# A decoder kernel on one Trainium2 core: GpSimd waits for eight added pairs before the first half's scatters

## The chip, the cores and the metric

The kernel runs on one core of one Trainium2 chip. The metric is the device time of one execution in microseconds (us). Five engines share the work: TensorE (PE, with PEld for its weight loads), VectorE (DVE), ScalarE (ACT), GpSimd (POOL) and SyncE (SP), which here only issues DMAs. They run their own instruction streams and meet at semaphores.

## The reference, cut to what matters

The program is a decoder of two layers on 64 sequences of 128 tokens with 128 features: each layer has self-attention, cross-attention and a feed-forward part, each followed by a residual sum and a layer norm. The change lies in the feed-forward part of the first layer, a mixture of experts:

```
gate_out = x @ gate_w                       # 8 experts, the best 2 of each token
out = sum over experts of swiglu(x, ew1[e], ew2[e], ew3[e]) * w[e]
out = out + swiglu(x, sw1, sw2, sw3)        # the shared expert, every token
x = layernorm(x + out)
```

## The kernel before, in words

The program is a row of blocks, one after the other; within a block every engine has its own list. The experts' block is `experts_sparse`. All 64 sequences lie in SBUF: `routed_x` holds the tokens as rows, `routed_xT` turned. The block has three parts.

First the routing: DVE finds the two experts of each token and the row ("slot") of a buffer in DRAM that it goes to. Its result is `idx`, signalled by `placed`.

Then two things side by side. The shared expert works on all tokens, two sequences (a pair) at a time, 32 pairs. For pair u, PE computes two products (L1911, signals `h_ps` and `hu_ps`), ACT takes a tanh of the first (L1991, `tanhed`), DVE forms the gated product (L2108 and L2113, `gated`), PE multiplies it by the third weight two pairs later (L1919, `out_ps`), and DVE adds the residual into `routed_xT` (L2118, `added`). Each engine writes out its first four pairs and runs the rest in a loop of four pairs a round (the `pipeline` helper, with `ring` = 4). SP stores each added pair (L1876). Meanwhile POOL scatters token rows to their slots with indirect DMAs, one for each sequence and choice (L2178). The tokens are cut in two halves of 32 sequences: the first half's 64 scatters (`scatter(0, n)`: 32 first choices, a wait and two small operations at L2174 and L2176, 32 second choices) are issued at once, as soon as `idx` is there.

Last the blocks: 144 blocks of 128 slots, each of one expert. SP loads a block (L1881), PE turns it and runs its products (L1949, L1952, L1961, L1969, L1976), ACT and DVE do the gating (L1999, L2003, L2007, L2012; L2127, L2132), and POOL scatters the rows to `results` (L2187). In this part POOL alternates these with the second half's 64 scatters (`scatter(1, b)`).

The order around the change is each engine's program order. SP issues all 32 stores, then waits for the first half's scatters (L1882), then loads blocks. PE leaves the shared expert only after all 32 pairs are added (L1930). POOL's result scatters stand behind the first half's scatters. The semaphore `added` is counted up by DVE at L2118, once for each pair.

Of the kernel before, what the change touches and what calls it, by code (L numbers as in the profile page):

```python
# [1772 lines left out]
def experts_sparse(K, D, tag, routed, nseq):  # L1773
# [16 lines left out]
    with ExitStack() as ctx:  # L1790
# [3 lines left out]
        def sem(name):  # L1794
            return K.sem(tag + name)
# [49 lines left out]
        h_ps, hu_ps, out_ps, tanhed, opened, gated, added = (sem(n) for n in (  # L1845
            "h_ps", "hu_ps", "out_ps", "tanhed", "opened", "gated", "added"))
# [19 lines left out]
        with nc.Block(no_gpsimd_drain=True) as block:  # L1866
            @block.sync
            def _(sp):
                sp.dma_start(route[:], D["c_route"]).then_inc(consts_in, 16)
                sp.dma_start(token[:], D["c_token"]).then_inc(consts_in, 16)  # L1870
                for t, name in enumerate(("t_gate", "t_up", "t_down")):
                    sp.dma_start(tern[t], D[name]).then_inc(late_in, 16)
                sp.dma_start(causal, D["c_causal"]).then_inc(late_in, 16)
                def store(u):
                    need(sp, added, u.done())
                    sp.dma_start(shared_rows[u.n][:, :, 2, :], of_pair(acc[:], u)).then_inc(shared_out, 16)  # L1876
                pipeline(sp, store, ring, pairs, 0, ring, pairs, pairs)

                def step(b):
                    need(sp, kept[b.slot], (b - deep).landed())  # L1880
                    sp.dma_start(xb[b.slot][:], slot_blocks[b.n]).then_inc(xb_in[b.slot], 16)  # L1881
                sp.wait_ge(scattered[0], 16 * nseq)  # L1882
                pipeline(sp, step, deep, nblocks, 0, deep, few, few)
                sp.wait_ge(scattered[1], 16 * nseq)
                pipeline(sp, step, deep, nblocks, few, few, nblocks, nblocks)
                sp.wait_ge(shared_out, 16 * pairs)
                for i in range(deep):
                    sp.wait_ge(kept[i], 16 * len(range(i, nblocks, deep)))
# [274 lines left out]
            @block.gpsimd  # L2163
            def _(pool):
                K.clear(pool)
                pool.wait_ge(placed, 4)
                pool.wait_ge(K.emptied, 16 * (nblocks // BLANKS))

                def scatter(h, n):
                    k, s = n // hseq, h * hseq + n % hseq  # L2170
                    if n == hseq:
                        there = slice(h * hseq, (h + 1) * hseq)
                        pool.wait_ge(scattered[h], 16 * hseq)
                        pool.tensor_scalar(x[:, there, P:P + 1].bitcast(U32), token[:, there].rearrange("p (s a) -> p s a", a=1),  # L2174
                                           1, None, ALU.add).then_inc(relabelled, 1)
                        pool.tensor_copy(x[:, there, P + 1:P + 2], p2[:, there, :]).then_inc(relabelled, 1)  # L2176
                        pool.wait_ge(relabelled, 2 * h + 2)
                    pool.indirect_dma_start(slots, bass.IndirectOffsetOnAxis(idx[k][:, s:s + 1], 0), x[:, s, :],  # L2178
                                            None).then_inc(scattered[h], 16)

                for n in range(nseq):
                    scatter(0, n)
                for b in range(nblocks):
                    if b < nseq:
                        scatter(1, b)
                    pool.wait_ge(ob_sb, b + 1)
                    pool.indirect_dma_start(results, bass.IndirectOffsetOnAxis(xb[b % deep][:, P:P + 1].bitcast(U32), 0),  # L2187
                                            ob[b % ring][:], None).then_inc(kept[b % deep], 16)
                for i in range(deep):
                    pool.wait_ge(kept[i], 16 * len(range(i, nblocks, deep)))  # L2190
                pool.dma_reset()
# [78 lines left out]
```

## Time and profile before

| | us |
|---|---|
| median of 3 runs | 2801.65 (2795.28 to 2804.2) |
| the profiled execution | 2807.06 |
| its span, first to last instruction | 2805.3 |

The shared expert's part lies at 1152 to 1312 us of the span, the blocks at 1312 to 1680. All views of the profile count us from the start of the span. An engine's idle time is given with what ended it: a line of another engine, a DMA, "issue" (the profile shows nothing that it waited for) or "remote" (a semaphore was counted up at that moment, but no instruction of the core that counts it up had ended then).

### The profile page before, as it was taken

Reading aid. Unit: us, or ns where it says so; the run is one execution under the profiler, and the core shown is the slowest. Engines: PE = TensorE matmul, PEld = TensorE weight load, DVE = VectorE, ACT = ScalarE, POOL = GpSimd, SP = SyncE. Lnnn points to the kernel's source line nnn. Section 1 sums busy time; section 2 is a strip of 40 time slices with the busy share of each in tenths; the row PEclk is TensorE's granted clock in tenths of the full one; section 3 lists DMA queues with packets and bytes.
Section 4 is the critical chain, followed back from the end, with each engine's and each line's share of the span. In section 5 each row is a group of like instructions: output and inputs, shape, how many; then the busy total and the mean of one; then the engine's idle time right before and its main releaser. Section 6 shows DMA issues by size and latency. Waiting matters only on the chain. (4 is left out here: it accounts for less than half of the span.)

```text
span 2805.3 us, 96096 instructions
## 1 busy us (share of the span) xinstructions
PE 2554.0 (91%) x29930; PEld 2038.5 (73%) x30057; DVE 1849.7 (66%) x5434; ACT 1728.6 (62%) x6375; POOL 1396.3 (50%) x2914
## 2 busy tenths in 40 slices
PE   7999999999999999448777989999999899999995
PEld 6888887677777776337555776888888688888884
DVE  3556554688888886325223445888888578888886
ACT  4666664455555554002334664888888688888873
POOL 2333332343433433440655445777777456666664
PEclk9999999999999999669978999999999999999997
DMA  5323232111111111112222221111111111111100
GB/s 154 102 81 89 78 108 62 36 51 45 50 47 47 50 45 30 56 48 55 64 60 62 66 62 49 52 50 50 50 50 48 34 30 33 31 29 32 30 27 11
DMA packets 270163, 151.39 MB, mean 54 GB/s; under 512 B 51777, under 2 KB 263745, under 8 KB 270017
## 3 DMA queue, kind: packets, MB, share of 16 engines
q1 hardware_dynamic: 261312, 131.57, 17.4%
q0 software_dynamic: 8704, 17.97, 1.8%
q8 instruction: 79, 1.29, 0.2%
q14 instruction: 68, 0.55, 0.1%
HBM read 92.52 MB, written 48.51 MB: 50 GB/s over the span
## 5 line engine op out<-in xcount | busy, mean ns | idle before, releaser
L1196 ACT ACTIVATE pr<-psS,small 128x128 f32<-128x128 f32 x1024 | 365.8, 383 | 94.4 <-DVE small L1267 91.9
L1638 DVE TENSOR_REDUCE small<-psS 128x2 f32<-128x496 f32 x512 | 321.2, 669 | 88.2 <-PE psS L1497 87.0
L1590 ACT ACTIVATE pr<-psT 120x512 f32<-120x512 f32 (+1 forms) x384 | 215.0, 595 | 138.8 <-PE psT L1493 123.9
L1481 PE MATMUL psT<-cross_Qm,cross_xf 32*120 32x512 f32 (+1 forms) x768 | 292.1, 641 | 0.5 <-ACT pr L1590 0.2
L2187 POOL DMA_INDIRECT results<-experts_ob,experts_xb x144 | 138.4, 961 | 233.6 <-ACT experts_ob L2007 217.9
L1196 ACT ACTIVATION_READ_ACCUMULATOR pr<-psS,small 128x1 f32 x1024 | 225.9, 221 | 0.0
L2127 DVE SCALAR_TENSOR_TENSOR experts_bgh<-experts_bth,psS 128x256 f32<-128x256 f32 x144 | 60.6, 421 | 232.3 <-ACT experts_bth L1999 146.9
L1486 PE MATMUL psS<-cross_xf,cross_Qm 32*128 32x248 f32 x1024 | 204.9, 423 | 1.1 <-DVE small L1638 0.8
L1267 DVE TENSOR_REDUCE small<-psS 128x8 f32<-128x1024 f32 x128 | 156.7, 1224 | 61.6 <-PE psS L1160 61.6
L963 POOL TENSOR_SCALAR pr<-pr,small 128x120 f32<-128x120 f32 x512 | 178.8, 366 | 19.3 <-DVE small L917 19.3
L821 ACT ACTIVATE pr<-psS,small 128x120 f32<-128x120 f32 x512 | 178.6, 389 | 5.0 <-DVE small L936 5.0
L1497 PE MATMUL psS<-cross_xf,cross_Qm 32*128 32x248 f32 x1024 | 177.9, 372 | 0.0
L489 ACT ACTIVATE pr<-pr,small 128x48 f32<-128x48 f32 x512 | 166.8, 331 | 3.7 <-DVE small L556 3.7
L1119 PE MATMUL psT<-ident,pr 128*128 128x128 f32 x1024 | 162.0, 281 | 0.2
L1160 PEld LDWEIGHTS psS<-self_qk,self_Qm 32*128 32x128 f32 x2048 | 125.8, 188 | 46.1 <-issue 46.1
L2178 POOL DMA_INDIRECT slots<-routed_x,experts_idx x128 | 123.2, 962 | 65.8 <-issue 38.4
L1160 PE MATMUL psS<-self_qk,self_Qm 32*128 32x128 f32 x2048 | 150.4, 286 | 0.0
L475 ACT COPY self_Y<-psW 128x512 f32<-128x512 f32 x128 | 68.7, 589 | 127.0 <-PE psW L460 127.0
L1481 PE MATMUL psS<-cross_Qm,cross_xf 32*120 32x512 f32 (+1 forms) x256 | 144.0, 642 | 0.0
L1512 PEld LDWEIGHTS psW<-pr,cross_Vx 120*32 120x32 f32 (+1 forms) x4096 | 104.1, 110 | 52.8 <-issue 51.9
L1512 PE MATMUL psW<-pr,cross_Vx 120*32 120x128 f32 (+1 forms) x4096 | 138.3, 276 | 0.6 <-ACT pr L1590 0.6
L1590 ACT ACTIVATE pr<-psS 120x512 f32<-120x512 f32 (+1 forms) x128 | 76.1, 595 | 99.0 <-PE psT L1493 99.0
(330 smaller groups left out, 7996.9 us busy)
## 6 DMA issues: line engine op xcount, KB each, us to landing
self_parts<-results SPq DMA_DIRECT2D x64, 192.0 KB, 2.4
slots<-blank SPq DMA_DIRECT2D x18, 520.0 KB
experts_xb<-slots SPq DMA_DIRECT2D x144, 65.0 KB
self_near<-in_x SPq DMA_DIRECT2D x128, 64.0 KB, 1.8
between<-self_xo SPq DMA_DIRECT2D x128, 64.0 KB, 1.6
cross_x<-between SPq DMA_DIRECT2D x128, 64.0 KB, 1.8
cross_res<-between SPq DMA_DIRECT2D x128, 64.0 KB, 1.8
self_x<-in_x SPq DMA_DIRECT2D x64, 64.0 KB, 1.8
```

The lines of the kernel that those rows point to most:

```text
L489: last = act.activation(head(pr[e.slot], h), head(pr[e.slot], h), ACT.Exp, bias=nmax[e.slot % 2][:, h:h + 1], accum_out=tot[e.slot][:, h:h ...
L821: last = act.activation(pr[b.slot][:, i * P:i * P + CTX], S0[:, i * P:i * P + CTX], ACT.Exp, bias=nmax[b.slot % 2][:, i:i + 1], accum_out= ...
L963: last = pool.tensor_scalar(pr[w.slot][:, i * P:i * P + CTX], pr[w.slot][:, i * P:i * P + CTX], inv[w.slot][:, i:i + 1], 1.0, ALU.mult, AL ...
L1119: last = pe.transpose(W[half][:, n * P:(n + 1) * P], pr[t.slot % 4][:, (4 * half + n) * P:(4 * half + n + 1) * P], K.ident[:])
L1160: last = pe.matmul(K.S[u.slot % 2][:, 512 * half + m * P:512 * half + (m + 1) * P], Qm[i.slot % 2][rows(g), m * P:(m + 1) * P], qk[i.slot] ...
L1196: last = act.activation(pr[e.slot % 4][:, cols], K.S[e.slot % 2][:, cols], ACT.Exp, bias=nmax[e.slot % 4][:, n:n + 1], accum_out=tot[k.slo ...
L1481: pe.matmul(to[0:size, :], xf[t.slot][rows(g), every][:, places[ck]], Qm[t.slot][rows(g), :], start=True, stop=False)
L1486: pe.matmul(to[:, 0:CTX + P], Qm[c.slot][rows(g), P * j0:P * j0 + P], xf[c.slot][rows(g), every], start=True, stop=True)
L1497: pe.matmul(to[:, 256:256 + CTX + P], Qm[c.slot][rows(g), P * j0 + P:P * j0 + 2 * P], xf[c.slot][rows(g), every], start=True, stop=True).t ...
L1512: last = pe.matmul(W1[rows(g), cols], Vx[t.slot][0:size, ck, g, 32 * j:32 * j + 32], PT[2 * ck + g // 2][0:size, 512 * (g % 2) + P * j:512 ...
L1590: act.activation(PT[k][0:sizes[ck], 512 * n:512 * n + 512], T[turn[2 * r + n]][0:sizes[ck], :], ACT.Exp).then_inc(exped, 1)
L1638: dve.tensor_reduce(nmax[c.slot % 2][:, J * sg[n] + j0:J * sg[n] + j0 + 2], src, AX.X, ALU.max, negate=True).then_inc(maxed, 1)
```

## The change

One wait is added ahead of the first half's 64 scatters. POOL waits there until DVE has counted `added` up to eight, that is until pairs 0 to 7 are added. Nothing else is changed.

```diff
                     pool.indirect_dma_start(slots, bass.IndirectOffsetOnAxis(idx[k][:, s:s + 1], 0), x[:, s, :],
                                             None).then_inc(scattered[h], 16)
 
+                pool.wait_ge(added, 8)
                 for n in range(nseq):
                     scatter(0, n)
                 for b in range(nblocks):
```

## Rows read from the trace of the kernel before

**Rows 1.** Windows: stretch, length, busy PE/PEld/DVE/ACT/POOL (count), clock, DMA share, GB/s.
```profile
1152.40:1312.30 159.90, 91.90 (x496) 81.34 (x496) 54.68 (x97) 17.80 (x30) 61.05 (x66) 0.74 0.17 52
1312.30:1680.00 367.70, 294.26 (x1566) 229.39 (x1567) 120.40 (x286) 177.86 (x570) 194.90 (x205) 0.91 0.23 63
```

**Rows 2.** Timeline of POOL: start, duration, line, operation, [idle before, what ended it].
```profile
1149.82 1.43 POOL L2178 DMA_INDIRECT slots<-routed_x,experts_idx  x1 [27.11 <-DVE routed_x L2093]
...
1189.42 0.96 POOL L2178 DMA_INDIRECT slots<-routed_x,experts_idx  x1 [0.30 <-issue]
1191.79 0.35 POOL L2174 TENSOR_SCALAR routed_x<-experts_token 128x32 uint32<-128x32 uint32 x1 [1.41 <-DMA slots<-routed_x,experts_idx]
...
1233.09 0.96 POOL L2178 DMA_INDIRECT slots<-routed_x,experts_idx  x1 [0.30 <-issue]
1322.84 0.96 POOL L2187 DMA_INDIRECT results<-experts_ob,experts_xb  x1 [88.79 <-ACT experts_ob L2007]
```

**Rows 3.** Timeline of DVE, the adds of the shared expert's pairs.
```profile
1158.18 0.42 DVE L2118 SCALAR_TENSOR_TENSOR routed_xT<-psW,routed_x 128x256 f32<-128x256 f32 x1
...
1235.06 0.42 DVE L2118 SCALAR_TENSOR_TENSOR routed_xT<-psW,routed_x 128x256 f32 x1
...
1243.33 0.42 DVE L2118 SCALAR_TENSOR_TENSOR routed_xT<-psW,routed_x 128x256 f32 x1
...
1254.31 0.42 DVE L2118 SCALAR_TENSOR_TENSOR routed_xT<-psW,routed_x 128x256 f32 x1
...
1306.71 0.42 DVE L2118 SCALAR_TENSOR_TENSOR routed_xT<-psW,routed_x 128x256 f32 x1
...
1311.06 0.42 DVE L2118 SCALAR_TENSOR_TENSOR routed_xT<-psW,routed_x 128x256 f32<-128x256 f32 x1 [0.98 <-PE psW L1919]
```

**Rows 4.** Timeline of ACT, the tanh of pairs 3 to 7.
```profile
1158.41 0.60 ACT L1991 ACTIVATE experts_th<-psS 128x512 f32<-128x512 f32 x1 [2.57 <-PE psS L1911]
1168.53 0.60 ACT L1991 ACTIVATE experts_th<-psS 128x512 f32<-128x512 f32 x1 [9.51 <-remote]
1201.47 0.60 ACT L1991 ACTIVATE experts_th<-psS 128x512 f32<-128x512 f32 x1 [32.35 <-remote]
1241.38 1.08 ACT L1991 ACTIVATE experts_th<-psS 128x512 f32<-128x512 f32 x2 [39.31 <-remote]
```

**Rows 5.** Timeline of PE, the first products of pairs 4, 5 and 6.
```profile
1159.89 1.89 PE L1911 MATMUL psS<-routed_xT,e 128*128 x8
...
1162.52 1.03 PE L1911 MATMUL psS<-routed_xT,e 128*128 x4
...
1170.11 2.07 PE L1911 MATMUL psS<-routed_xT,e 128*128 x4 [3.07 <-DVE experts_gh L2108]
```

**Rows 6.** Windows of the shared expert's part with and without scatters.
```profile
1160.00:1234.00 74.00, 13.49 (x53) 10.10 (x51) 3.42 (x6) 1.19 (x2) 55.24 (x60) 0.57 0.17 56
1250.00:1300.00 50.00, 50.00 (x308) 46.16 (x307) 32.58 (x58) 11.34 (x19) 0.00 (x0) 1.00 0.17 50
```

**Rows 7.** Timeline of SP's queue, the first loads of blocks.
```profile
1312.27 16.73 SPq L1881 DMA_DIRECT2D experts_xb<-slots  x10
```

**Rows 8.** Timeline of the blocks' part, one burst of POOL's scatters.
```profile
1405.56 0.96 POOL L2187 DMA_INDIRECT results<-experts_ob,experts_xb  x1 [2.34 <-ACT experts_ob L2007]
...
1410.59 0.38 PE L1961 MATMUL psS<-ident,experts_bgu 128*128 128x128 f32 x2
...
1414.36 0.37 ACT L2003 COPY experts_bguT<-psS 128x256 f32<-128x256 f32 x1 [1.13 <-remote]
```

**Rows 9.** Waits of 1312 to 1530 us: total us, times, longest.
```profile
ACT experts_bguT L2003 <- remote: 28.3, 14, 4.0
```

**Rows 10.** DMA queues of 1192 to 1235 us: packets, MB, share of 16 engines.
```profile
q0 software_dynamic: 1056, 2.20, 15.6%
q8 instruction: 1, 0.02, 0.2%
```

## The prediction

> **What bounds the kernel now.** I read the windows by stage first, then the timelines of POOL, DVE, ACT and PE through the shared expert's part, then the waits and the DMA queues. The windows send the reader to one place: from 1152.40 to 1312.30 us PE has work for 91.90 of 159.90 us [rows 1]. Inside it are two regimes [rows 6]. From 1160 to 1234 us PE is busy for 13.49 of 74 us and the granted clock averages 0.57 (from 1170 on it is the low one of the two levels, 1.2 GHz, after PE fell idle); from 1250 to 1300 PE is busy throughout at 1.00. In the first stretch POOL issues scatters back to back, in the second it issues nothing. The scatters run from 1149.82 to 1233.09+0.96=1234.05, 64 of them in 84.2 us with one pause before 1191.79 [rows 2].
>
> What stands in the first stretch is seen when PE's and ACT's timelines are laid side by side. PE issued the first product of pair 4 in its row at 1159.89, of pair 5 at 1162.52, of pair 6 at 1170.11 [rows 5]. ACT, which needs nothing else by then, takes pair 4 at 1168.53, pair 5 at 1201.47 and pair 6 at 1241.38, each time released by a "remote" count [rows 4]: PE's signals arrive some 7, 38 and 69 us after the matmuls by the profile. Pair 3's tanh at 1158.41 was still on time. PE's own starts follow DVE's signals at once (3.07 us idle, ended by DVE, at 1170.11). So it is PE's signals that are late while POOL scatters without a break, from about 9 us after its start on. DVE's adds show the price: pair 0 at 1158.18, pair 3 at 1235.06, pair 4 at 1243.33, then a steady row from pair 8 at 1254.31 to pair 28 at 1306.71, (1306.71-1254.31)/20=2.62 us a pair, and pair 31 at 1311.06 [rows 3]. The block loads start right behind, at 1312.27 [rows 7]; PE too passes on only after the last add. The last add sets the start of the blocks; the scatters are ready 78 us earlier.
>
> **The change part by part.** The added wait removes nothing and moves 64 scatters, the two small operations between them, and all that stands behind them on POOL.
>
> When eight pairs are added: pair 0 is added at 1158.18, before any signal is late. At 2.62 us a pair, pair 7's add ends at 1158.18+7x2.62+0.42=1176.9. POOL starts at 1177 instead of 1149.82, 27.2 us later, and ends its 64 scatters at 1177+84.2=1261.2; by the pause, where POOL waited 1.41 us for the landing [rows 2], they land by 1262.6. Behind the wait on POOL stand only these scatters and, from 1322.84 on, the blocks' results [rows 2]; SP asks for the scatters only when its stores are out, at 1312.27. The 27.2 us are hidden as long as the shared expert ends after 1262.6. The wait instruction itself is one count that POOL looks at once; it lies in the same cover. No DMA is added or taken; the stores, one for each add, move with the adds.
>
> What the shared expert gains or loses: without any late signal it would add pair 28 at 1158.18+28x2.62=1231.5 and pair 31 another 1311.06-1306.71=4.35 us later, at 1235.9. In the profile it is 1311.06: 75.2 us are lost. They are lost in the stretch from POOL's start to the add that follows its end, 1149.82 to 1243.33, 93.5 us long. So of 93.5 us only 18.3 counted as progress: some 9 before the first late signal and 9 worth, three or four pairs, that trickled through later. After the change this stretch lies from 1177 to 1270.5, with pairs 8 to 31 still to do. They are 24x2.62=63 us of work, so the stretch still lies wholly inside the shared expert, unless its progress is over three times what it was.
>
> The price of the scatters on a shared expert in its steady loop isn't in the trace; the bounds are:
> - no loss: the shared expert ends at 1235.9 and the scatters' landing at 1262.6 sets the blocks, 1312.27-1262.6=49.7 us gained;
> - the whole stretch lost: 1235.9+93.5=1329.4, 18.3 us more than 1311.06;
> - the same progress as before, 18.3 us: the last add at 1235.9+75.2=1311.1, nothing gained.
>
> The nearest rows are those of the blocks' part, where PE, ACT and DVE are in loops and POOL issues bursts of six indirect DMAs. In the burst that begins at 1405.56 the transposes of 1410.59 end at 1410.97 and ACT gets their signal at 1414.36, 3.4 us late and again "remote" [rows 8]. That is 5 us into the burst, in code that has been round its loop, and it happens 14 times on this line alone until 1530 [rows 9]. So late signals need no first pass through a loop; they come with POOL's unbroken scatters, here perhaps after 5 us rather than 9. With 5 the progress is 18.3-4=14.3 us and the last add comes 4 us later than now. I take the middle between 0 and 4: +2 us. The eight pairs that now run undisturbed ahead of the scatters are paid for by pairs that wait behind them: the loss only moves.
>
> Sum: blocks' start +2 us; the blocks themselves, their loads and POOL's second half keep their order, 0. The profiled execution is 2807.06, its span 2805.3 with 1.8 us around it; 2807.06+2=2809. The median of the runs is 5.4 us under the profiled one, so 2809-5.4=2804 us. From no change one can tell about 0.3%, 8.4 us.
>
> **The rivals.** First, the stall belongs to code that runs for the first time. For it: ACT's late pairs 4 to 6 and DVE's late pairs 3 to 5 lie at the entry and in the first round of the loop, which starts at pair 4, and nothing is late in later rounds. Eight adds put the scatters behind that round. Then the shared expert ends at or soon after 1235.9 and the scatters' landing at 1262.6 decides: 49.7 us less, 2807.06-49.7-5.4=2752; if the loop still slows to half its pace under the scatters, 24 pairs take 126 us at 5.24, of which 84 lie beside the scatters (16 pairs) and 8x2.62=21 behind them, the end comes at 1282 and the time is 2772. Against it: PE had issued the products in time and what came late was their count, the same lateness repeats in loops of the blocks' part, and the instruction queue has one packet beside 1056 of the scatters' from 1192 to 1235, with DMA engines 15.6% busy for these [rows 10]. The Trainium skill has a rule on this side, "Runtime: NRT & Kernel Launch", section "Instruction fetch mechanics": a taken branch to a page outside the two that are held waits for a DMA fetch. By that rule the loop entry would be what stalls and 2752 would be right; the trace shows no fetch that ends any of these waits.
>
> Second, on the slower side: the scatters now meet a full PE. Before, PE had little to do for the first 3 us of the scatters. If late signals begin after a certain amount of PE's work and not after a time, the 9 us of free progress shrink to a few, and if the trickle dries up too, up to all 18.3 us go. It decides from 8.4 us of lost progress on: of the 18.3, less than 9.9 remain. The time is then 2810 to 2820. For it: the 5 us of the blocks' part. Against it: two pauses, between and behind the two halves of the scatters, let signals through whatever the start is like.
>
> **How the numbers follow.** Forecast (the loss moves, -6 to +8 us, 2790 to 2810): 0.66. First-pass rival, 2752 to 2775: 0.18. Slower rival, 2810 to 2820: 0.16. The range 2790 to 2818 holds the forecast and most of the slower rival, and leaves the first out. Faster by over 0.3%: 0.18 and a bit of the forecast's edge, 0.20. Slower by over 0.3%: 0.16 and a bit, 0.18. Within: 0.62.
>
> **What would show it.** Right: POOL's first scatter near 1177, eight adds before it at 2.62 us; then, some 5 to 9 us later, "remote" waits of ACT at L1991 of 10 us and more, PE idle, the clock low again, until POOL's pause near 1218 and its end near 1261; the last add near 1311 and the first block load right behind it. Wrong: no such waits under the scatters, the last add before 1290 and block loads released by the scatters' landing near 1263 (first rival), or the last add behind 1320 (second). If pair 7's add comes much later than 1177, the loss is not the scatters' at all.

## The result and the profile after

The changed kernel takes 2807.77 us in the median of 20 runs (2804.11 to 2812.21), the kernel before 2802.19 us in the median of 20 runs (2795.28 to 2806.68). The ratio is 1.0019, with a 95% interval of 1.0013 to 1.0026: 5 to 6 us slower, inside the 0.3% that was called no change, and well inside the range of 2790 to 2818. The profiled execution took 2810.02 us, its span 2808.2.

POOL's timeline of the kernel after (start, duration, line, operation, idle before and what ended it), answering to [rows 2]:

```profile
1178.53 1.23 POOL L2178 DMA_INDIRECT slots<-routed_x,experts_idx  x1 [55.43 <-DVE routed_xT L2118]
...
1220.38 0.35 POOL L2174 TENSOR_SCALAR routed_x<-experts_token 128x32 uint32<-128x32 uint32 x1 [1.41 <-DMA slots<-routed_x,experts_idx]
...
1261.76 0.96 POOL L2178 DMA_INDIRECT slots<-routed_x,experts_idx  x1 [0.30 <-issue]
```

The wait works: POOL's first scatter is released by an add of DVE, 28.7 us later than before. From there the row has its old shape: 64 scatters in 1262.72-1178.53=84.2 us, with the one break of 1.41 us in the middle.

DVE's adds after (L2118), pairs 0, 7, 10, 11, 12, 13 and 31, answering to [rows 3], and ahead of two of them the gated products of pairs 12 and 15 (L2113). Each of these needs PE's second product of its pair and PE's third product of two pairs before:

```profile
1158.76 0.42 DVE L2118 SCALAR_TENSOR_TENSOR routed_xT<-psW,routed_x 128x256 f32<-128x256 f32 x1
...
1177.10 0.42 DVE L2118 SCALAR_TENSOR_TENSOR routed_xT<-psW,routed_x 128x256 f32 x1
...
1185.82 0.69 DVE L2113 TENSOR_TENSOR experts_gu<-experts_gh,psS 128x512 f32<-128x512 f32 x1 [1.79 <-remote]
1186.42 0.42 DVE L2118 SCALAR_TENSOR_TENSOR routed_xT<-psW,routed_x 128x256 f32 x1
...
1199.33 0.42 DVE L2118 SCALAR_TENSOR_TENSOR routed_xT<-psW,routed_x 128x256 f32 x1
...
1238.00 0.42 DVE L2118 SCALAR_TENSOR_TENSOR routed_xT<-psW,routed_x 128x256 f32 x1
...
1270.38 0.69 DVE L2113 TENSOR_TENSOR experts_gu<-experts_gh,psS 128x512 f32<-128x512 f32 x1 [20.49 <-remote]
1270.99 0.42 DVE L2118 SCALAR_TENSOR_TENSOR routed_xT<-psW,routed_x 128x256 f32 x1
...
1315.28 0.42 DVE L2118 SCALAR_TENSOR_TENSOR routed_xT<-psW,routed_x 128x256 f32<-128x256 f32 x1 [0.98 <-PE psW L1919]
```

Up to pair 9 the adds come every 2.62 us; pairs 11, 12 and 13 take 13, 39 and 33 us. ACT's tanh of pairs 12 to 17 in the same stretch, answering to [rows 4]:

```profile
1182.59 0.60 ACT L1991 ACTIVATE experts_th<-psS 128x512 f32<-128x512 f32 x1 [2.11 <-issue]
1188.77 0.60 ACT L1991 ACTIVATE experts_th<-psS 128x512 f32<-128x512 f32 x1 [5.58 <-PE psS L1911]
1207.81 0.60 ACT L1991 ACTIVATE experts_th<-psS 128x512 f32<-128x512 f32 x1 [18.44 <-issue]
1248.58 0.60 ACT L1991 ACTIVATE experts_th<-psS 128x512 f32<-128x512 f32 x1 [40.17 <-remote]
1270.43 1.08 ACT L1991 ACTIVATE experts_th<-psS 128x512 f32<-128x512 f32 x2 [21.26 <-remote]
```

And PE's own timeline there, the first and the second product of pair 15 at L1911 and the third product of pair 13 at L1919, answering to [rows 5]:

```profile
1190.24 1.13 PE L1911 MATMUL psS<-routed_xT,e 128*128 x4 [0.78 <-DVE experts_gh L2108]
1199.47 2.08 PE L1911 MATMUL psS<-routed_xT,e 128*128 x4 [8.10 <-DVE experts_gu L2113]
1201.34 1.92 PE L1919 MATMUL psW<-e,experts_gu 128*128 128x128 f32 x8
```

Laid side by side they show the lateness again: the first product of pair 15 is done at 1190.24+1.13=1191.37, and ACT starts on it at 1248.58, 57 us later; it had been idle for 40.17 us, since its tanh of pair 14, which was itself late. Pair 15's second product is done at 1199.47+2.08=1201.55 and pair 13's third at 1201.34+1.92=1203.26; DVE, idle for 20.49 us, starts the gated product that needs both at 1270.38, 67 us after the later one, and the add of pair 13 right behind it. PE itself answers DVE within 0.1 us: the gated product of pair 13 ends just before 1199.47. Signals to PE are on time, signals from PE are not. (The profile models the ends of matmuls, so it can't tell a late signal from a product that was itself late to be complete.) The matmuls at 1199.47 take 2.08 us instead of 1.13: PE has idled, and the granted clock has fallen to the lower of its two levels, 1.2 GHz (0.50 from 1199 to 1238 us).

The windows of the kernel after (columns as in [rows 1]): the stretch of [rows 1], and the row of scatters once signals are late:

```profile
1152.40:1312.30 159.90, 89.99 (x477) 79.64 (x478) 53.07 (x94) 17.81 (x30) 63.33 (x67) 0.73 0.16 50
1187.00:1262.00 75.00, 15.29 (x52) 11.38 (x50) 4.11 (x7) 1.79 (x3) 55.96 (x61) 0.56 0.17 56
```

PE's busy time in the whole stretch is 89.99 us against 91.90: the hole is nearly as large as before and has moved. PE works 15.29 of 75 us at a clock of 0.56, as it did 13.49 of 74 us from 1160 on [rows 6]. SP's first block loads, and ACT's waits in the blocks' part (1316 to 1534 us: total us, times, longest), answering to [rows 7, 9]:

```profile
1316.49 13.27 SPq L1881 DMA_DIRECT2D experts_xb<-slots  x9
```

```profile
ACT experts_bguT L2003 <- remote: 35.2, 14, 4.3
```

The blocks start 1316.49-1312.27=4.2 us later, right behind the last add as before. Until the end of the span 2.9 of these 4.2 us are left; the late signals inside the blocks are there in both kernels.

### The profile page after: what moved, and what is told of

It reads as the page before. It is cut to its first block and busy times, and to the rows that moved or that the text cites. A ratio compares the mean times of both kernels' runs of the same rounds, so it can differ in the third digit from the quotient of the medians.

```text
span 2808.2 us, 96096 instructions
## 1 busy us (share of the span) xinstructions
PE 2555.4 (91%) x29930; PEld 2038.6 (73%) x30057; DVE 1850.8 (66%) x5434; ACT 1730.2 (62%) x6375; POOL 1401.0 (50%) x2914
```

## The experiments

For each run one number tells most: the time from the first add to the last. Without any late signal it is 77.7 us (31 pairs; the first experiment). What a kernel needs beyond that is called lost here; before loses 152.9-77.7=75.2 us and after 156.5-77.7=78.8 us. This number and the first block load are those of one profiled execution; the ratios are to runs of before made beside each run.

| run | median, us | ratio to before (95%) | lost, us | first block load, us |
|---|---|---|---|---|
| before (trace) | 2802.19 | | 75.2 | 1312.27 |
| after (trace) | 2807.77 | 1.0019 (1.0013 to 1.0026) | 78.8 | 1316.49 |
| wait32 | 2814.43 | 1.0038 (1.0021 to 1.0056) | 0 | 1321.69 |
| pause2 | 2768.04 | 0.9883 (0.9858 to 0.9909) | 0.1 | 1272.71 |
| pause4 | 2744.72 | 0.9800 (0.9772 to 0.9828) | 0.7 | 1257.05 |
| pause6 | 2741.02 | 0.9796 (0.9779 to 0.9812) | 16.2 | 1251.40 |
| pause8 | 2763.49 | 0.9877 (0.9861 to 0.9894) | 40.5 | 1277.20 |
| pause4_wait8 | 2769.64 | 0.9901 (0.9885 to 0.9918) | 1.1 | 1284.21 |
| inflight2 | 2782.08 | 0.9953 (0.9930 to 0.9976) | 44.9 | 1279.54 |
| gap1 | 2779.80, one run | | 53.8 | 1289.87 |
| gap3 | 2745.51, one run | | 0.2 | 1252.40 |
| sp_plain | 2729.47, one run | | 0.3 | 1235.53 |
| pool_work | 2728.38, one run | | 0.3 | 1234.90 |
| pool_plain | 2726.30, one run | | 0.1 | 1236.16 |

The last three leave out the placing of the first half's tokens, and gap1 to pool_plain are single runs; before ran at 2793 to 2806 us beside them.

**All scatters behind the shared expert (wait32).**

```diff
-                pool.wait_ge(added, 8)
+                pool.wait_ge(added, pairs)
```

> The wait is for all 32 added pairs instead of eight, so no scatter runs beside the shared expert. Theory (the loss comes with the first half's scatters and only moves with them): the shared expert runs undisturbed, its last add comes near 1236 us, the 64 scatters follow from 1237 to 1321 us, the first block load near 1323, some 11 us later than in the kernel before: 2802+11=2813 us. Rival (the shared expert stalls for a reason of its own, code that runs for the first time or its stores): pairs 3 to 6 stay late without any scatter, the last add comes behind 1270 and the time is 2840 us or more.

The last add, the first scatter and the first block load of this run:

```profile
1236.02 0.42 DVE L2118 SCALAR_TENSOR_TENSOR routed_xT<-psW,routed_x 128x256 f32<-128x256 f32 x1 [0.98 <-PE psW L1919]
```

```profile
1237.45 1.23 POOL L2178 DMA_INDIRECT slots<-routed_x,experts_idx  x1 [114.43 <-DVE routed_xT L2118]
```

```profile
1321.69 17.14 SPq L1881 DMA_DIRECT2D experts_xb<-slots  x10
```

With nothing on POOL the shared expert ends at 1236.4, as the prediction worked out from the pace (1235.9). Then 84 us of scatters stand alone, and the blocks start 9.4 us later than before. So before pays in full for its overlap: side by side the two cost 162.4 us from the first scatter to the first load, one after the other only 9 us more. This alone doesn't say what it is in the scatters that stops PE's signals.

**A pause in the row of scatters (pause4, pause2, pause8, pause6).** Here the change's wait for added pairs is absent. GpSimd starts at once, as before, and after every 4th scatter waits until all so far have landed; likewise for the others.

```diff
                 for n in range(nseq):
                     scatter(0, n)
+                    if n % 4 == 3:
+                        pool.wait_ge(scattered[0], 16 * (n + 1))
```

> No wait for added pairs; after every fourth scatter of the first half POOL waits until all that it has issued have landed. Theory (PE's signals are let through when POOL's scatters have landed, so their lateness grows only within a burst): bursts of 5 us with pauses of 1.4 us, the scatters end near 1149.8+84.2+15x1.4=1255 us, the shared expert loses at most 2.4 us a burst and ends at 1240 to 1275, the first block load comes at 1258 to 1277 instead of 1312 us: 2750 to 2767 us. Rival (each scatter costs PE a fixed share, 75.2 us over 64, pause or not): the last add stays near 1311 and the time at 2802 us.

> As the one with a pause after every fourth scatter, but after every second. Theory: the scatters end near 1149.8+84.2+31x1.4=1277 us, the shared expert is hardly late and ends at 1236 to 1250, the landing sets the first block load near 1279: 2769 us, slower than with pauses after four unless that one still loses more than 1.5 us a burst. Rival (fixed price of a scatter): 2802 us, the last add near 1311.

pause4's first pause on POOL, its window of 1160 to 1230 us, and all of ACT's waits for late first products from 1150 to 1290 us:

```profile
1158.54 0.96 POOL L2178 DMA_INDIRECT slots<-routed_x,experts_idx  x1 [1.77 <-DMA slots<-routed_x,experts_idx]
```

```profile
1160.00:1230.00 70.00, 70.00 (x425) 64.42 (x425) 44.26 (x80) 15.53 (x26) 41.58 (x45) 0.99 0.30 90
```

```profile
ACT experts_th L1991 <- remote: 4.1, 1, 4.1
```

PE is busy for all 70 us at a clock of 0.99, under the same scatters; ACT's late waits fall from 81.2 us in the kernel before to 4.1 us. Now the scatters are last: they end with the 16th pause at 1257, and the blocks start there. The time is 5 us under the 2750 to 2767 expected, because the 2.4 us a row that were allowed for didn't come. In pause2 no signal is late, but 32 pauses put the scatters' end at 1272.7. Its loops go through their first pass beside the scatters and keep the pace of 2.62 us, so the first pass isn't the cause.

> The kernel before, with GpSimd waiting after every 8th of the first half's 64 scatters until that scatter has landed (8 scatters take some 10.5 us). Theory (PE's signals begin to be late about 5 us into an unbroken row and are let through when the row has landed): each row of 8 loses a few us at its end, then frees the signals; the first signals of ACT are late by 2 to 6 us once a row, the shared expert's last add comes at 1245 to 1265 us, the scatters end near 1149.8+84.2+7x1.5=1245, and the time is 2740 to 2765, slower than with the pause after every 4th. Rival (only the count of pauses matters, each buys a fixed amount, with 16 pauses buying 62 us): 8 pauses buy half, some 30 us, and the time is about 2772. Rival (the pace of the scatters matters and not the landing): no gain, 2800.

> The pause after every 6th scatter, between those after every 4th (2745 us) and every 8th (2763 us). The scatters end near 1149.8+84.2+10x1.6=1250 us. If signals begin to be late about 5 us into a row, a row of 6 (7.6 us) loses about 2 us of PE's time each, 10 times, and the last add comes near 1255; both ends nearly meet, and the time is 2738 to 2752: no better than after every 4th by more than a few us.

ACT's late waits of 1150 to 1290 us in pause8:

```profile
ACT experts_th L1991 <- remote: 59.6, 11, 8.7
```

and in pause6, with its 64th scatter:

```profile
ACT experts_th L1991 <- remote: 35.4, 10, 6.6
```

```profile
1243.11 0.96 POOL L2178 DMA_INDIRECT slots<-routed_x,experts_idx  x1 [0.30 <-issue]
```

(These sums take the "remote" waits alone; in pause6 waits of up to 5.5 us stand under "issue".)

pause6's time came out as expected. Its scatters end at 1243.11+0.96=1244.07 and its last add stands at 1250.19, both some 5 to 6 us earlier than expected; the last add sets the first block load, 1251.40, as in the kernel before. pause8's time is inside the 2740 to 2765 expected, but its last add, at 1275.98, is 11 us behind the latest that was expected: a row of 8 costs more than "a few us" (its profiled execution was the slowest of its four, 2770.51 us). The four runs size it, as an estimate from one profiled execution each. A scatter takes 1.26 us. A row of 4 (5.1 us) loses nothing; of 6 (7.6 us, 10.7 rows) 16.2/10.7=1.5 us; of 8 (10.1 us) 40.5/8=5.1 us. Each row thus has some 5 to 6 us free, and from there on what it takes is lost. The rival that each pause buys a fixed amount is close to this in form, and its size was off: it had 62/16=3.9 us, where pause8's 8 pauses buy (75.2-40.5)/8=4.3 us each and pause6's 10 buy (75.2-16.2)/10=5.9 us. The 32 pauses of pause2 don't decide it, since 16 leave only 0.7 us to buy. The rival that only the pace of the scatters matters, with no gain at all, falls.

**What in the scatters does it (sp_plain, pool_work, pool_plain).** In sp_plain SyncE writes the same 64 tiles and GpSimd idles; in pool_work GpSimd computes meanwhile; in pool_plain GpSimd issues the tiles itself, as plain DMAs.

```diff
 # sp_plain and pool_work, on SyncE
+                sp.wait_ge(placed, 4)
+                sp.wait_ge(K.emptied, 16 * (nblocks // BLANKS))
+                for n in range(nseq):
+                    if n == hseq:
+                        sp.wait_ge(relabelled, 2)
+                    sp.dma_start(slot_blocks[n], x[:, n % hseq, :]).then_inc(scattered[0], 16)
 # pool_work, for each skipped scatter (K.pr, K.zeros: spare tiles)
+                        for i in range(2):
+                            pool.tensor_copy(K.pr[3][:, 2 * P:4 * P], K.zeros[:].rearrange("p a d -> p (a d)")).then_inc(idled, 1)
+                            pool.wait_ge(idled, 2 * n + i + 1)
 # pool_plain, for each scatter of the first half
+                        pool.dma_start(slot_blocks[n], x[:, s, :]).then_inc(scattered[h], 16)
```

> Leaves out the placing of the first half's tokens: SP writes the same 64 tiles of rows, as plain DMAs of the same size, to the slots in order ahead of its stores; POOL issues none of the first half's scatters. Theory (what makes PE's signals late is POOL's indirect DMAs, not the bytes): no remote wait above 2 us in the shared expert, the last add near 1236 and the first block load right behind it, 2802-75=2727 us. Rival (the DMA traffic itself or the DMA engines): PE's signals are late as before, the last add at 1290 or later, 2780 us or more.

> SyncE writes the first half's 64 tiles in slot order as plain DMAs, and GpSimd in place of each scatter makes two copies of 128x256, each waited for: GpSimd is busy, with no DMA of its own. It leaves out the placing of the first half's tokens by expert. Theory (the DMA work of GpSimd's scatters is what delays PE's signals): no late signal, the last add at 1234 to 1240 us. Rival (a busy GpSimd is enough, whatever it does): ACT's waits for PE's products of 10 us and more come back while the copies run, the last add behind 1260.

> GpSimd issues the first half's 64 tiles itself, as plain DMAs in slot order and not as indirect ones. It leaves out the placing of the first half's tokens by expert. Theory in its wide form (any unbroken row of GpSimd's software DMAs delays PE's signals): late signals as before, the last add behind 1260 if the row lasts as long, less where the row is shorter. Narrow form (only the indirect ones): no late signal, the last add at 1234 to 1240 us, time near 2730.

pool_work, POOL's first row of copies and the window:

```profile
1146.88 30.49 POOL L2186 COPY pr<-zeros 128x256 f32<-128x256 f32 x64 [27.03 <-DVE routed_x L2099]
```

```profile
1160.00:1230.00 70.00, 70.00 (x429) 64.44 (x428) 45.79 (x81) 16.02 (x27) 42.59 (x105) 1.00 0.32 90
```

pool_plain, the same two:

```profile
1148.71 17.32 POOL L2179 DMA_DIRECT2D slots<-routed_x  x32 [27.02 <-DVE routed_x L2093]
```

```profile
1160.00:1230.00 70.00, 70.00 (x430) 64.49 (x430) 45.45 (x81) 16.13 (x27) 24.68 (x47) 1.00 0.32 95
```

In all three PE is busy for all 70 us and the last add comes at 1234 to 1235. A busy GpSimd doesn't do it, nor do the bytes, nor 32 plain DMAs in an unbroken row of 17.3 us (0.54 us each), three times as long as a row of scatters has free. The narrow form stands: it is the indirect DMAs. Nor is it the packets: in before and in pool_plain the 65 DMAs that GpSimd issues from 1148 to 1236 us are 2080 packets and 4.33 MB on the same queue, q0. One difference goes with the form and was not tried by itself: the plain DMAs write 128 rows side by side, the scatters each row to a slot of its own. The Trainium skill, "DMA: Bandwidth & Descriptors", section "SWDGE vs HWDGE vs iDMA", describes one path for both forms: GpSimd's software writes the descriptors of direct and indirect DMAs into the same rings in SBUF. If that shared path were what delays PE's signals, pool_plain would be as late as the scatters; the measurement decides, and it is not.

**What lets the signals through (inflight2, gap1, gap3).** inflight2 has two semaphores in turn (its other lines only wait for both where one was waited for), and after scatter n GpSimd waits for scatter n-1 alone; gap1 and gap3 wait for no landing, and GpSimd makes one or three copies after every 4th scatter.

```diff
 # inflight2: scatters count up turn[n % 2]
+                    if n:
+                        pool.wait_ge(turn[(n - 1) % 2], 16 * ((n - 1) // 2 + 1))
 # gap3 (gap1: 1 for 3)
+                    if n % 4 == 3:
+                        for i in range(3):
+                            pool.tensor_copy(K.pr[3][:, 2 * P:4 * P], K.zeros[:].rearrange("p a d -> p (a d)")).then_inc(idled, 1)
+                            pool.wait_ge(idled, 3 * (n // 4) + i + 1)
```

> The kernel before, with two semaphores for the first half's scatters, and GpSimd waiting after scatter n for the landing of scatter n-1: never all of them landed, at most about two outstanding. If a limit on the outstanding scatters is enough, no signal of PE is late, the last add comes at 1236 to 1241 us, and the first block load stands behind the scatters' end, 1250 to 1275; the time is 2735 to 2765. If the signals are only let through when nothing is outstanding, they stay late (waits of ACT of 10 us and more that nothing visible ends), the last add comes behind 1290 and the time is 2790 or more.

> The kernel before, with one copy of 128x256 on GpSimd, waited for, after every 4th scatter of the first half: about 0.5 us in which it issues no scatter, and no wait for a landing. If it is any break in GpSimd's row that lets PE's signals through, no signal is late, the last add comes at 1236 to 1242 us and the time is near 2740. If the break has to last until the scatters have landed (some 1.3 to 1.6 us), the signals stay late, the last add comes behind 1280 and the time is over 2780.

> As gap1, with three copies after every 4th scatter: about 1.5 us without a scatter, as long as the pause for the landing of every 4th, and no wait for a landing. If the length of the break decides, this is as the pause after every 4th: last add at 1236 to 1242 us, scatters out by about 1256, first block load there, time 2738 to 2752. If GpSimd must itself wait at a semaphore for the landing, the signals stay late and the last add comes behind 1280.

ACT's late waits in inflight2 (its lines of ACT stand 2 further), its first and its 64th scatter, then ACT's late waits in gap1:

```profile
ACT experts_th L1993 <- remote: 58.5, 9, 16.2
```

```profile
1147.07 1.42 POOL L2184 DMA_INDIRECT slots<-routed_x,experts_idx  x1 [27.72 <-DVE routed_x L2095]
...
1235.71 0.96 POOL L2184 DMA_INDIRECT slots<-routed_x,experts_idx  x1 [0.32 <-issue]
```

```profile
ACT experts_th L1991 <- remote: 69.2, 8, 13.5
```

gap3, its first break on POOL and the scatter behind it, and the window:

```profile
1154.31 1.33 POOL L2185 COPY pr<-zeros 128x256 f32<-128x256 f32 x3
...
1155.92 0.98 POOL L2178 DMA_INDIRECT slots<-routed_x,experts_idx  x1 [0.28 <-POOL pr L2185]
```

```profile
1160.00:1230.00 70.00, 70.00 (x431) 64.52 (x430) 45.02 (x81) 16.12 (x27) 55.54 (x79) 1.00 0.30 90
```

gap3 is as good as pause4 without waiting for any landing: a break of some 1.6 us is what counts, and three waited copies do for it. gap1's break of 0.7 us (0.42 of copy and the 0.28 to the next scatter) lets something through, 53.8 us lost and not 75, but not enough: the last add is behind 1280, as the second case had it, and the time is at that case's edge. inflight2 fell between them too: limiting the scatters to two in flight leaves ACT waits of up to 16 us. The limit hardly binds, though: its 64 scatters take 1236.67-1147.07=89.6 us against 84.2, so an unbroken row has about two under way as it is. Its time spreads widely, 2769 to 2798 us, and the profiled execution, with the 44.9 us lost, is the fastest of the ten. What gap3 can't tell apart is whether the break must be that long by itself or until the last scatter has landed, since a landing takes as long (pause4's pauses are 1.6 to 2.3 us).

**The change on top of the pauses (pause4_wait8).** The edit is pause4's, in the kernel after.

> The pause after every 4th scatter together with the wait of the change. Theory (the wait only moves the stretch in which signals are late; with that gone nothing is left for it to help): the scatters start 27 us later, end near 1257+27=1284 us, behind the shared expert's last add at 1236 to 1241, and set the first block load; the time is 27 us over that of the pause alone, 2770 to 2774. Rival (the wait has a gain of its own, hidden so far by the late signals): 2745 or less.

The first block load comes at 1284.21, 27.2 us behind pause4's 1257.05, and the ratio is 0.9901 against 0.9800: 0.0101 of 2799 is 28 us. With the late signals gone the eight adds of wait cost their full delay. The change has no gain of its own; in the kernel after its delay is only hidden by the loss.

## Why the prediction was right

- **The wait.** Pair 7's add was to end at 1176.9 and the scatters at 1261.2; it was 1177.5 and 1262.7, and POOL started 1.0 us after the add. The 27 us of delay lay under the shared expert, as said. pause4_wait8 shows the cover: without it they cost 27 us.
- **The loss moves.** The stretch from POOL's start to the add behind its end is 1270.99-1178.53=92.5 us (93.5 forecast). Pair 13, whose add ends it, would have come at 1158.76+13x2.62=1192.8 undisturbed; it came 78.2 us later, so 14.3 us counted as progress (13.7 by the whole loss of 78.8 us, as the prediction counted). That is the lower of the two figures of the prediction (18.3 by the rows of the stretch, 14.3 by the burst in the blocks' part). That it meets 14.3 so closely is luck: that figure rests on one burst and carries the 9 us of trickle over unchanged.
- **The size.** The forecast took the middle, +2 us; it was +4.2 us at the last add and at the first block load. The first late wait, DVE's 1.79 us ahead of 1185.82, began 5.5 us after POOL's start, so the blocks' row was the better witness than the 9 us of the stretch itself. pause6 and pause8 put the free time of a row at 5 to 6 us. Why the kernel before had 9 us (its tanh at 1158.41 was on time, 8.6 us after POOL's start) stays open; that PE's work shortens it, as the second rival has it, was not tested.
- **After the shared expert.** Forecast 0; the blocks gave 1.3 us back by the span. The profiled executions differ by 2810.02-2807.06=3.0 us (2809 was forecast for the later one), the medians by 5.6 us; single executions of one kernel spread over 8 to 11 us, so the two don't conflict, and what the blocks give back is not resolved by one trace of each.
- **First rival, first-pass code.** Refuted: in pause2 and gap3 the first pass and the loop's entry run at full pace beside scatters, and after is late in later rounds. The Trainium skill's rule on a taken branch ("Runtime: NRT & Kernel Launch", "Instruction fetch mechanics") is not what stalls here.
- **Second rival, slower.** It needed less than 9.9 us of progress; 14.3 were left. Its sign was right and its size was not reached; its reason was not tried by itself.

The prediction's bound for no loss at all was 49.7 us less, with the scatters behind the eight adds. Broken rows that start at once go further: pause6, 55 us under before, is the best version that computes the whole reference, 2741.02 us, 0.9796 (0.9779 to 0.9812) of before; pause4 can't be told from it.

Left open: by which path on the chip the indirect DMAs hold up PE's signals, and whether the indirect form or the scattered rows do it; and the blocks' part, where the same waits of ACT sum to 28.3 us [rows 9] and no pause was tried.

## What to carry to other kernels

When an engine waits on a "remote" count long after the producer's instruction has ended, look for what another engine does in an unbroken row, here GpSimd's indirect DMAs, before blaming the producer. Moving the row moves the loss; breaking it, here for 1.6 us after every 4th, removes it. The pauses cost time too: after every 6th 16 us are still lost and the time is the same, because the row ends earlier. Look at which of the two, the broken row or the work beside it, ends last. A cause that is not removed hides the cost of a delay: the same wait that costs 4 us here costs 27 us once the row is broken.

## What the runs showed of the hardware that was not expected

- Of two forms of DMA from the same engine only the indirect one delays PE's signals: 64 plain ones in 38 us cost nothing, 64 indirect ones in 84 us cost 75 us.
- A row of indirect DMAs has some 5 to 6 us free before PE's signals are late (about 9 us in the kernel before); a break of 0.7 us after every 4th restores that in part, one of 1.6 us wholly.
- Keeping at most two of them in flight is not enough (44.9 us lost), but that is hardly fewer than an unbroken row has. Whether none outstanding is needed, or only the break, was not told apart.
